# Where the input and residual loads of a strip are issued: between the exps of attention, or mostly behind the last one

### What does this kernel compute?

```
x = x + proj(attention(ln_c(x)))        # q, k, v from a 96 -> 288 projection
    # attn = softmax(q k^T + rel_pos(q)), q: 64 rows of a window, k and v: 144 rows
    # out  = attn v, for each of 2 x 32 x 32 windows and 6 heads
t = tokens(x)
t = t + quantized_ffn(ln_t(t))          # 96 -> 384 -> 96, relu
x = image(t)
```

### What was edited?

Before, input piece c is issued behind exp 2c+1 of attention, and the last four input pieces are each followed by a piece of the residual. After, input pieces 0 to 2 are issued behind exps 1 to 3; then the queue waits for the sixteenth and last exp, and issues the four pieces of the residual and the input pieces 3 to 6 one behind the other. The number of loads, their sizes and what they wait on besides are as they were.

```diff
             def load_x_during_attn(i):
                 sp.wait_ge(ln_xc, nth(i + 2, NL, 0))
-                for c in range(NK):
-                    sp.wait_ge(exp_done, nth(i, 2 * QUADS, 2 * c + 1))
+                for c in range(3):
+                    sp.wait_ge(exp_done, nth(i, 2 * QUADS, c + 1))
                     load_x_chunk(i + 2, c)
-                    if c >= NK - NQ:
-                        load_residual(i, c - NK + NQ)
+                sp.wait_ge(exp_done, nth(i, 2 * QUADS, 2 * QUADS))
+                for f in range(NQ):
+                    load_residual(i, f)
+                for c in range(3, NK):
+                    load_x_chunk(i + 2, c)
```

### What does the profiler show before the change?

One profiled execution on the slowest core, in us unless ns is written; L12 is line 12 of the kernel. 1 busy time (PEld: TensorE's weight loads), 2 busy tenths in 40 slices (PEclk: granted clock), 3 DMA queues, 4 the chain that ended last, 5 costly groups with the idle time before them and its releaser, 6 DMA issues.

```text
span 6528.9 us, 236191 instructions
## 1 busy us (share of the span) xinstructions
PE 5539.4 (85%) x94480; PEld 3729.1 (57%) x94480; DVE 5125.0 (78%) x8688; ACT 3706.5 (57%) x5618; POOL 2115.7 (32%) x1804
## 2 busy tenths in 40 slices
PE   5888888888888888888888888888888888888887
PEld 2655656556556555565555655655655555555555
DVE  4787777877877778778777788787787878877877
ACT  3555555555555555555555555555555555555555
POOL 0232333423423323234232342342332332332333
PEclk8999899999999999999999999999999999999999
DMA  3434344344343443444434434434344344344342
GB/s 70 79 77 80 70 78 82 74 82 79 78 82 73 78 81 76 78 77 80 82 66 79 82 75 83 80 77 83 74 83 79 77 81 80 78 80 80 77 80 56
DMA packets 380144, 506.69 MB, mean 78 GB/s; under 512 B 96936, under 2 KB 273657, under 8 KB 379298
## 3 DMA queue, kind: packets, MB, share of 16 engines
q1 hardware_dynamic: 379298, 492.96, 40.2%
HBM read 133.62 MB, written 50.33 MB: 28 GB/s over the span
## 4 chain that ended last, share of the span: by engine, by line
PE 64%; issue 14%; DVE 13%; ACT 6%; SPq 1%; DVEq 1%; DMA 1%; POOL 0%; ACTq 0%; POOLq 0%
PE ps L374 18%; PE ps L593 6%; DVE mx L1048 6%; PE ps L561 6%; PE ps L645 5%; PE ps L587 4%; PE ps L391 4%; PE ps L513 4%; PE ps L665 3%; PE ps L550 3%; PE ps L398 3%; PE ps L567 3%; DVE r L1130 2%; PE ps L630 2%; ACT lnv L809 2%
## 5 line engine op out<-in xcount | busy, mean ns | idle before, releaser
L1204 POOL TENSOR_TENSOR arena<-arena 128x448 f16<-128x448 f32 (+1 forms) x1024 | 1229.5, 1223 | 367.3 <-ACT arena L888 364.9
L1070 DVE TENSOR_TENSOR arena<-arena 128x704 f16<-128x704 f32 (+1 forms) x1024 | 1096.6, 1107 | 319.9 <-ACT arena L888 317.9
L1214 POOL TENSOR_TENSOR z<-y,bq 96x512 f16<-96x512 f16 x256 | 277.4, 1084 | 3217.2 <-ACT y L937 3208.3
L888 ACT ACTIVATE arena<-ps 128x1152 f32<-128x1152 f32 (+1 forms) x1024 | 946.9, 968 | 566.5 <-PE ps L561 559.6
L859 ACT CAST arena<-ps 96x512 f16<-96x512 f32 (+2 forms) x1216 | 726.4, 603 | 950.4 <-PE ps L374 918.3
L1048 DVE TENSOR_REDUCE mx<-ps 128x3 f32<-128x432 f32 x2048 | 1111.7, 600 | 151.4 <-PE ps L513 144.9
L1027 DVE TENSOR_TENSOR arena<-ps,arena 96x512 f16<-96x512 f32 (+2 forms) x1216 | 793.4, 671 | 433.3 <-ACT arena L859 431.9
L513 PEld LDWEIGHTS ps<-k_stack,q_stack 106*64 106x64 f16 x12288 | 407.9, 110 | 755.0 <-DVE mx L1048 540.7
L513 PE MATMUL ps<-k_stack,q_stack 106*64 106x144 f16 x12288 | 634.5, 232 | 181.3 <-DVE mx L1048 127.3
L593 PE MATMUL ps<-v_main,arena 128*64 128x33 f16 x24576 | 660.0, 186 | 129.0 <-issue 128.3
L593 PEld LDWEIGHTS ps<-v_main,arena 128*64 128x64 bf16 (+1 forms) x24576 | 614.1, 116 | 145.4 <-issue 145.1
(11 more groups left out here) (133 smaller groups left out, 11819.2 us busy)
## 6 DMA issues: line engine op xcount, KB each, us to landing
q_stack<-arena SPq DMA_DIRECT2D x1920, 64.0 KB, 2.4
k_stack<-arena SPq DMA_DIRECT2D x1152, 99.0 KB, 4.1
x_in<-in_x_strips SPq DMA_DIRECT2D x390, 192.0 KB, 2.5
x_res<-in_x_queries SPq DMA_DIRECT2D x256, 192.0 KB, 2.7
y_strips<-y_sb SPq DMA_DIRECT2D x256, 192.0 KB, 2.2
q_stack<-arena SPq DMA_DIRECT2D x768, 48.0 KB
v_left<-v_tmp SPq DMA_DIRECT2D x512, 51.0 KB, 1.9
x_in<-in_x_strips SPq DMA_DIRECT2D x65, 36.0 KB, 1.8
```

What stands on the lines that cost most here:

```text
L888: activation(p32[q % NPS][:, cols].rearrange("p (b n) -> p b n", b=len(banks)), ps[:, banks[0]:banks[0] + len(banks), 0:H * 64], ACT.Exp). ...
L1070: tt(p_lo[q % NPS][:, cols], p32[q % NPS][:, cols], hi[:, cols], ALU.subtract).then_inc(plo_dve, 1)
L1204: tt(p_lo[q % NPS][:, cols], p32[q % NPS][:, cols], hi[:, cols], ALU.subtract)\
```

### How long did it take before?

| what | value |
|---|---|
| time, median of 3 | 6512.8 us |
| profiled execution, its time and its span | 6530.66 us and 6528.9 us |
| mean granted TensorE clock | 0.957 |
| PE busy | 5539.4 us (85%) |
| DVE busy | 5125.0 us (78%) |
| ACT busy | 3706.5 us (57%) |
| POOL busy | 2115.7 us (32%) |
| chain that ended last | PE 64%, issue 14%, DVE 13%, ACT 6% |
| DMA queue of data | 492.96 MB, 40.2% of 16 engines |
| DMA queue of instructions | 13.60 MB in 830 packets |

### What happened to the run time?

Change in run time: -0.77%.

The changed kernel takes 6458.96 us (median of four runs, 6452.0 to 6461.9), the kernel before, on the same chip, 6509.61 us (four runs, 6498.45 to 6514.31). The ratio is 0.9923 with a 95% interval of 0.9899 to 0.9948: 0.77% or 51 us faster.

What follows compares the result with a forecast made beforehand. The prediction took attention's chain to run on TensorE, with VectorE binding after the change. A 1.2 us gain less a 0.5 us charge, times 64 strips, took 45 us off 6512.8: 6468 us, range 6390 to 6560.

Steps and rivals of the forecast that it cites:

- The fetch waits behind the loads: In attention, TensorE's instruction fetches (13.60 MB in 830 packets) were said to queue behind 192 KB loads.
- The stops are put down to loads beside them, so that up to 3.1 us per strip comes free on TensorE: Stops inside `values` matmul groups, 200.2 us in all, were read as fetches behind loads; removal frees up to 3.1 us per strip.
- VectorE then binds, and 1.2 us per strip is what can be gained: In attention, VectorE, busy 6.90 of 7.00 us, was to become the limit, leaving an estimated gain of 1.2 us per strip.
- TensorE keeps its clock: In the attention stretch with the biggest stop, TensorE was to keep its full clock instead of 0.91.
- The burst of eight loads takes 4.9 us and is through before the key copies: Behind the last exp, 1,380 KB at about 288 GB/s was to take 4.9 us, so no copy or residual add waits.
- The burst costs 0.5 us per strip in the last two `values` groups: The last two `values` groups need instructions while the eight loads run; 0.5 us per strip was charged.
- The strongest way to slower, a fetch behind the whole burst: Tail fetch queues behind eight loads: 2 us stop per strip, only 1 us gained, 6577 us; slower by over 0.2% had 0.25.

### Why was the prediction right, and where its steps were off?

**The main cause.** The time fell from 6509.6 to 6459.0 us because input and residual loads no longer run beside TensorE's instruction fetch in the second half of attention. There TensorE takes one 16 KB packet of instructions per 252 matmuls and weight loads, and where it has to stop for one, it goes on 1.4 us after that packet has come. The mean time from one restart of TensorE to the restart behind the next packet fell from 4.10 to 3.78 us, mostly by an earlier start of the packet: 1.31 instead of 1.51 us after the restart before it. The packet itself took 1.07 instead of 1.11 us, and TensorE restarted 1.40 instead of 1.48 us after its end. With seven copies inside HBM (1,344 KB a strip) put where the loads had been, the interval rose to 4.37 us and the kernel took 1.0145 of the time before. With only the four residual loads put back it was 4.01 us and 0.9968. With no load in attention at all it was 3.87 us and 0.9918. These three ran in rounds in which the kernel before took 6529 to 6531 us, so their ratios are sound, while their intervals compare only roughly with 4.10 and 3.78 us.

The Trainium skill's page "Runtime: NRT & Kernel Launch", section "Instruction fetch mechanics", says that a sequencer fetches pages of 16 KiB, 256 instructions, through a DMA queue of its own while it executes; the 16,384-byte packets and the spacing of the stops agree. It calls the cost of crossing a page boundary "mostly hidden"; here the stops at it are 0.53 to 0.77 us in one strip of attention and up to 1.48 us in another, both with no load beside them, so the measurement decides. The Trainium skill's page "DMA: Bandwidth & Descriptors", section "Queues, rings and completion order", says that each DMA engine takes turns between its queues packet by packet; that fits a fetch that starts later beside data, though no run here shows the turns themselves.

**Step by step.**

- *The fetch waits behind the loads*: it held, as above, and writes into SBUF were not the cause. The copies inside HBM write none of it and cost more than the loads did.
- *The stops are put down to loads beside them, so that up to 3.1 us per strip comes free on TensorE*: this step failed. The stops in `values` fell from 200.2 to 151.1 us, 0.77 us per strip. The stop of 1.49 us that was shown next to a load is 1.48 us long in the changed kernel, with no load near. In attention a stop comes with nearly every packet of instructions; a load only lengthens it. Several stops at the same place in several strips, with and without a load, would have told this from the trace of before: in strip 40 of it, the last stop of attention begins 4.8 us after the last load was issued, 1.8 us after that load had landed, and is still 0.65 us long.
- *VectorE then binds, and 1.2 us per strip is what can be gained*: the first half held, the size was somewhat too large. Between the seventh exp of a strip and the end of the sixteenth, VectorE was idle 0.92 us per strip before and 0.21 us after. From the first exp to VectorE's last output of attention it took 30.89 us before and 29.90 us after in the traces, and the period of a strip went from 99.98 to 98.73 us, 1.25 us less. But the medians are 51 us apart, 0.8 us per strip. With half of the `values` matmuls left out both schedules took 29.31 us for this part and were 13.5 us apart in all.
- *TensorE keeps its clock*: it held. Time at half clock, 15 to 30 us after the first exp, fell from 2.6 to 0.3 us per strip. It is the smaller part, as far as this comparison tells: intervals from restart to restart that ran at full clock throughout went from 4.04 to 3.76 us, 0.28 of the 0.32 us.
- *The burst of eight loads takes 4.9 us and is through before the key copies*: no wait came of it, but the size was off. From the first issue to the last landing it took 8.3 us on average over 63 strips. The first key copy was issued 0.7 us after that on average, and in 8 strips before the last load had landed. Nothing waited for data all the same: from the last `values` matmul, past the projections, to the transposes of the attention output took 5.65 us before and 5.59 us after, and from there to the first residual add 8.78 us in both.
- *The burst costs 0.5 us per strip in the last two `values` groups*: this step failed. From the last exp to the last `values` matmul took 5.09 us before and 4.88 us after. In the strips of the second loop the second fetch after the last exp does come later, 5.5 instead of 4.0 us behind it (medians). But the fetch after that comes only some 18 us behind the exp in both kernels: this packet carries instructions for the projections, where 512-column matmuls use it up slowly, so nobody waits for it.
- *The strongest way to slower, a fetch behind the whole burst*: the mechanism exists, but not at this place. With the same burst issued behind the ninth exp instead of the sixteenth the kernel took 1.0102 of the time before, with a single stop of 3.02 us in one strip, where the packet started 3.52 us after the restart before it.

The forecast of 6468 us is 9 us from the measured 6459.0 us, and that closeness owes something to luck. By the medians the change was worth 0.8 us per strip. The forecast was 0.7 us, but made up of a gain of 1.2 us, too large by half, and a charge of 0.5 us for a cost that did not come. The two errors nearly cancel.

### What carries over to other kernels?

Where a stage issues many short matmuls, count its instructions per microsecond against the packets of the instruction queue. If TensorE stops in the middle of a group, at equal distances in the program, look whether it is waiting for instructions; both kinds of DMA that ran beside it here, loads into SBUF and copies inside HBM, made that longer. The surest sign was that its restarts followed the ends of instruction packets at a fixed distance, here 1.4 us. Put bulk loads where each instruction lasts long (here the projections with 512 columns), even as a burst. And before crediting a stop to the load beside it, look for the same stop in strips or quads without one.

### What did the runs show of the hardware that had not been expected?

Fewer matmuls made the kernel slower. Without the low half of the softmax weights TensorE ran 79,120 matmuls instead of 94,480, and the kernel took 1.0105 of the time before. The granted clock fell from 0.957 to 0.915, time at half clock rose from 8.7 to 17.5 us per strip, and in some strips the clock was still at its lower level (1.2 instead of 2.4 GHz) in the projections behind attention. That the clock is what made the kernel slower is argued from this, not tried by itself. A run of 21 matmuls of the projections in the chain of waits, in the kernel before and then in the one with fewer matmuls:

```profile
3104.68 4.19 PE ps L374 x21
```

```profile
3573.89 6.14 PE ps L374 x21
```

The loss lies in one of the two loops over the strips, by the median of a strip: 98.9 us in the first (100.3 us before), 103.2 us in the second (99.0 us before). The two hold the same work in the same order, and the places of the stops in the program differ between them. Time at half clock rose in both, from 10.3 to 14.7 us per strip in the first and from 5.5 to 18.7 us in the second. Why it rose so much more in the second is open.

Traffic inside HBM delayed the fetch more than loads into SBUF of about the same size: 1,344 KB a strip gave 4.37 us from restart to restart, 1,380 KB of loads gave 4.10 us. Data packets of the same 2,048 bytes took 123 ns on average in that stretch with the copies and 107 ns with the loads. Only these two kinds were compared, in different rounds of runs.
